# Holding one down product back across ScalarE's exponentials, moving its squares to the middle of a step, and one scan step in three with its spread product later

## The chip, the cores and the metric

The kernel runs on one core of one Trainium2 chip. The metric is the device time of one execution in microseconds (us); each time given is the median of some executions, and the profile is of one more execution.

## What is computed

The input is 4 sequences of 1024 tokens with 128 features. Three blocks follow each other, each on the layer norm of its input: half a mixture of experts, a selective state-space mixer, and half a mixture of experts again with the same weights.

```python
x = x + 0.5 * ffn(layernorm(x))
x = x + mixer(layernorm(x))
x = x + 0.5 * ffn(layernorm(x))

# ffn: 64 experts of 88 inner rows, 8 of them per token, and a shared one of 176 rows
rw = route(x)                       # sigmoid scores, 4 of 8 groups, top 8, normed, times 2.5
out = sum_e rw[:, e] * ((silu(x @ Wg[e].T) * (x @ Wu[e].T)) @ Wd[e].T) + shared(x)

# mixer: 128 channels, 64 states per channel
left, right = split(x @ W_up + b_up)
xc = silu(causal_conv3(left)); delta = softplus(xc @ W_delta + b_delta)
Bm, Cm = xc @ W_B + b_B, xc @ W_C + b_C
h[t] = exp(delta[t] * A) * h[t-1] + delta[t] * Bm[t] * xc[t]
y[t] = sum_n h[t] * Cm[t];  out = ((y + D_skip * xc) * silu(right)) @ W_down + b_down
```

## The kernel before

The 4096 tokens are 8 blocks of 512. The experts' inner rows are packed into 46 tiles of 128 (`TILES`), each computed for all tokens of a block, with the routing weight of a row multiplied in. One block of one of the two expert layers is a *job*; there are 16 (`JOBS`), so 736 tiles (`SLOTS`). All five engines walk through the same list of 736 slots, one tile in each, and everything else is laid between the tiles by tables that are made before the program is built.

For one tile TensorE makes the gate rows (three f16 matmuls: high and low halves) and the up rows (three more), `gate_up`. ScalarE makes `silu_g` from the gate rows (line 819), VectorE multiplies it with the up rows into `hid` (line 973), GpSimd multiplies by the routing weights `rw` (line 1132), and TensorE makes the *down product* (`down`, f32, which the profile shows as two matmuls `bank<-hid,wd`) `LAG` = 3 tiles later. `downs_at(slot)` says which down products stand behind a slot's gate and up rows. The results of gate and up products go round a ring of 4 PSUM banks (`RING`). So the gate product of tile t needs the silu of tile t-2, and the up product of tile t needs the `hid` product of tile t-2.

The mixer's scan runs beside this. The 64 states are 16 sets of 4 (`SETS`); one set of one block is a *step* (`MACROS` = 128 of them, on slots 66 to 671), and a step takes 4 or 5 slots (`macro_start`). `IN_MACRO[slot]` is (step, place s in it, its length n). In a step VectorE makes four inflows (`dbx`, lines 993 and 996) and four scans (line 1007): two of each ahead of the product of the step's first tile, the last pair of inflows and scan 2 behind that of its second, scan 3 behind that of its third. VectorE's inflows read the PSUM bank `SPREAD`, which TensorE fills by one product per step (`spread`, `bank<-bs,states_sb`); it may do so only when scan 3 of the step before is done, and stands behind the last slot of the step before. GpSimd multiplies the states by C (line 1143), and TensorE folds the four terms into the output (`add`, `bank<-arena,fold`) behind the down product of the next step's second tile. ScalarE makes the four decay factors of the *next* step (`decays`, line 811, Exp) ahead of the silu of a step's first tile. The exponential and the silu are in different table sets, so this costs it a table load before (line 843) and after (line 859). They stand at the slots `EXPONENTIALS`.

Two more chains are laid in by tables. `PREPARE` holds the steps of the next job: two turned products and their copies (`TURN1`, `TURN2`), the sums of squares (`SQUARES`, line 685: an ACTIVATE and a read of the accumulator per 128 columns), `RSTD` among the exponentials, `SCALE`, `BACK`, `SPLIT` (line 727), and 23 pieces of routing on VectorE, which `pieces` lays at the first and the fourth slot of steps with `room`. `MIXER` holds the same for the next block of the mixer (`LN_TURN`, `LN_SQUARES`, ... `CONV`, `DELTA`, `BC`). `product_at` puts the extra products only on slots in the middle of a step: s = 2 of 4, s = 2 or 3 of 5. The squares and the split had no such rule.

Of the kernel before, what the change touches and what calls it, by code (L numbers as in the profile page):

```python
# [19 lines left out]
WAYS = 4  # L20
# [37 lines left out]


def macro_start(m):  # L60
    return FIRST_SLOT + (LAST_SLOT - FIRST_SLOT) * m // MACROS

# [7 lines left out]
for _m in range(MACROS):  # L70
    _n = macro_start(_m + 1) - macro_start(_m)
    for _s in range(_n):
        IN_MACRO[macro_start(_m) + _s] = (_m, _s, _n)

EXTRA = {"first job": 10, "first block": 52, "first decays": 60, "last job": LAST_SLOT + 9}
# [15 lines left out]
def exponentials_at(slot):  # L91
    return min(s for s in EXPONENTIALS if s >= slot)


# [39 lines left out]
for _j in range(1, NJOBS):  # L134
    _layer, _blk = JOBS[_j]
    _last = _j == NJOBS - 1
    if not _last:
        ROUTED[_j] = next(s for s in range(_j * TILES - 2, 0, -1) if s not in TAKEN and
                          IN_MACRO.get(s, (0, 2, 5))[1:] in ((2, 4), (2, 5)))
        TAKEN.add(put(PREPARE, ROUTED[_j], _j, ROWS_OUT))  # L140
    _at = max(SPLITS[_j - 1] + 3, ROUTED[_j - 1] - 10, MIXED_AT[_blk] + 2 if _layer else 0) if _j > 1 else ROUTED[0] - 1
    _later = 1 if 1 < _j < NJOBS - 1 else 0
    _at = put(PREPARE, product_at(_at), _j, TURN1)
    put(PREPARE, _at + _later, _j, SQUARES, 0)
    _at = put(PREPARE, product_at(_at + (2 if 1 < _j < NJOBS - 2 else 1)), _j, TURN2)
    put(PREPARE, _at + _later, _j, SQUARES, 1)
    if _j == 1:
        put(PREPARE, ROUTED[0], 0, ROWS_OUT)
    _exp = put(PREPARE, exponentials_at(max(_at + 1 + _later, ROUTED[_j - 1] - 2)), _j, RSTD)
    SCORED[_j] = put(PREPARE, _exp + (3 if _j > 2 else 4), _j, TANH)  # L150
    put(PREPARE, _exp + 2, _j, SCALE)
    _at = put(PREPARE, product_at(_exp + 3), _j, BACK)
    SPLITS[_j] = put(PREPARE, max(_at + 2, (_j - 1) * TILES + 1), _j, SPLIT)
    longer((_j + 1) * TILES + LAG - 1, 68)
# [7 lines left out]
for _n in range(NBLK):  # L162
    if _n == 0:
        _steps = {LN_TURN: 49, LN_SQUARES: 50, LN_RSTD: EXTRA["first block"], LN_SCALE: 53, LN_BACK: 54, LEFT: 55, RIGHT: 55, TAP: 55,
                  CONV: 56, CONV_X: 57, DELTA: 58, EXPS: EXTRA["first decays"], BC: 62}
    else:
        _summed = (JOBS.index((0, _n)) + 1) * TILES + LAG - 1
        _steps = {LN_TURN: product_at(max(macro_start(SETS * (_n - 1) + 1), _summed + 3))}
        _steps[LN_SQUARES] = _steps[LN_TURN] + 1
        _steps[LN_RSTD] = exponentials_at(_steps[LN_SQUARES] + 1)  # L170
        _steps[LN_SCALE] = next(s for s in range(_steps[LN_RSTD] + 2, SLOTS)
                                if SCALE not in [step for _, step, *_ in PREPARE.get(s, ())])
        _steps[LN_BACK] = product_at(_steps[LN_SCALE] + 1)
        _steps[LEFT] = product_at(_steps[LN_BACK] + 2)
        _steps[RIGHT] = product_at(_steps[LEFT] + 1)
        _steps[TAP] = _steps[RIGHT]
        _steps[CONV] = next(s for s in range(_steps[TAP] + 1, SLOTS) if IN_MACRO[s][1:] in ((3, 5), (4, 5)))
        _steps[CONV_X] = _steps[CONV] + 3
        _steps[DELTA] = product_at(_steps[CONV_X] + 1)
        _steps[BC] = product_at(_steps[DELTA] + 1)  # L180
        _steps[EXPS] = exponentials_at(max(macro_start(SETS * (_n - 1) + 12), _steps[BC] + 1))
# [53 lines left out]
def downs_at(slot):  # L235
# [8 lines left out]
    if i in late:  # L244
        return tuple(j * TILES + k for k in late[i])
    return (slot - LAG,) if slot >= LAG else ()


# [5 lines left out]
def macaron(nc, x_in, w_up, w_delta, w_bc, w_down, vecs_in, a_log, gate_wt, gate_bias,  # L254
            weights_in, wd_in, states_in, fold_in, eye_in, centre_in, out):
    ctx = ExitStack()
    with ctx:
# [250 lines left out]
        def _(pe):  # L508
# [73 lines left out]

            def gate_up(t):
                j, i = divmod(t, TILES)
# [5 lines left out]
                for w, name, ready in ((wg, "g", s_g), (wu, "u", s_u))[0:2 if i != MERGED else 1]:  # L590
# [3 lines left out]
                    mm(dst, wh, lo, False, False)  # L594
                    mm(dst, wl, hi, False, True).then_inc(ready, 1)

            def down(t):
# [47 lines left out]
            for t in range(SLOTS + LAG):  # L645
                if t < SLOTS:
                    gate_up(t)
                    for what in PREPARE.get(t, ()):
# [7 lines left out]
                    if t in MIXES:  # L656
                        project(MIXES[t])
                for d in downs_at(t):
                    if d in (0, TILES // 2):
# [7 lines left out]
                if m is not None:  # L667
                    if s == 1 and m:
                        add(m - 1)
                    if s == n_slots - 1 and m < MACROS - 1:  # L670
                        spread(m + 1)

        @block.scalar
        def _(act):
# [128 lines left out]

            def decays(u):
                n, q = divmod(u, SETS)
                if q == 0:
                    act.wait_ge(s_rep[n % 2], 16 * (n // 2 + 1))
                for c in range(WAYS):
                    if u >= D_RING:
# [27 lines left out]
            for t in range(SLOTS):  # L837
# [4 lines left out]
                if t in EXPONENTIALS:  # L842
# [11 lines left out]
                    if first:  # L854
                        act.wait_ge(s_aneg, 2)
                        decays(0)
                    if m is not None and s == 0 and m < MACROS - 1:
                        decays(m + 1)
                    act.preload_act_table_set("silu_and_others")  # L859
# [377 lines left out]
```

## Time and profile before

| | before |
|---|---|
| median of 3 executions | 1967.06 us (1965.59 to 1969.25) |
| the profiled execution | 1968.86 us |
| its span in the profile | 1967.1 us |
| busy: TensorE, VectorE, GpSimd, ScalarE | 1888.9, 1632.1, 1629.2, 1298.3 us |
| slots 66 to 671, in which the steps run | 168 to 1816 us |

The profiled execution took 1.8 us more than its span. Busy time is the union of an engine's instructions. In the rows, PE is TensorE, DVE VectorE, ACT ScalarE and POOL GpSimd; `<-` in square brackets names what ended the idle time of the engine before the row. A matmul row's duration runs to its modelled end, so it overlaps the next one: what a matmul costs the engine is the distance of the starts. Rows of the timeline are merged where like instructions follow each other (x2, x4).

### The profile page before, as it was taken

What the parts mean: (1) busy time and instruction counts of PE and PEld (TensorE: products, weight loads), DVE (VectorE), ACT (ScalarE), POOL (GpSimd) and SP (SyncE); (2) the same over time, 40 slices, a digit from 0 to 9 for tenths busy, and PEclk for the clock granted to TensorE, in tenths of its full rate; (3) what the DMA queues carried; (4) which work ended last, traced back from release to release, by engine and by line L of the source; (5) the groups of instructions that cost most, each with busy time, mean ns of one, the idle gap of its engine ahead of it and who ended that gap; (6) DMA issues with size and microseconds to landing.
All of it is one profiled execution on the core that took longest, in us unless ns stands there. A gap on an engine that the chain in (4) does not pass through costs nothing. (4 is left out here: it accounts for less than half of the span.)

```text
span 1967.1 us, 25087 instructions
## 1 busy us (share of the span) xinstructions
PE 1888.9 (96%) x7752; PEld 800.2 (41%) x7752; DVE 1632.1 (83%) x2407; ACT 1298.3 (66%) x2177; POOL 1629.2 (83%) x1621
## 2 busy tenths in 40 slices
PE   9999999999999999999989999899999999999999
PEld 4443434344333443434434434344343333333444
DVE  5737898889998989988989899898998988988533
ACT  6456777767667776676777766777677667665422
POOL 3647989988898999878989999789898898889555
PEclk9999999999999999999999999999999999999999
DMA  6002002000020002000200020002000020010000
GB/s 250 1 1 75 22 22 81 22 22 22 26 71 22 26 20 79 22 22 27 76 22 28 22 75 23 22 27 66 32 22 22 27 75 27 17 30 14 1 6 6
DMA packets 30423, 72.59 MB, mean 37 GB/s; under 512 B 4688, under 2 KB 5456, under 8 KB 27856
## 3 DMA queue, kind: packets, MB, share of 16 engines
q1 hardware_dynamic: 30288, 70.98, 11.2%
q8 instruction: 61, 1.00, 0.2%
q14 instruction: 74, 0.61, 0.1%
HBM read 62.58 MB, written 8.39 MB: 36 GB/s over the span
## 5 line engine op out<-in xcount | busy, mean ns | idle before, releaser
L1132 POOL TENSOR_TENSOR hid<-hid,rw 128x512 f32<-128x512 f32 x704 | 890.8, 1278 | 166.6 <-DVE hid L973 112.8
L819 ACT ACTIVATE silu_g<-bank 128x512 f32<-128x512 f32 x736 | 426.1, 596 | 557.7 <-PE bank L510 550.8
L510 PE MATMUL bank<-hid,wd 128*128 128x512 f32 x1472 | 755.4, 598 | 3.9 <-POOL hid L1132 3.7
L1143 POOL TENSOR_TENSOR arena<-arena 128x512 f32<-128x512 f32 x512 | 653.2, 1276 | 102.2 <-DVE arena L1007 48.5
L973 DVE SCALAR_TENSOR_TENSOR hid<-bank,silu_g 128x512 f32<-128x512 f32 x736 | 489.7, 680 | 258.6 <-PE bank L510 134.3
L510 PE MATMUL bank<-xh,wg_high 128*128 128x512 f16 x1472 | 440.5, 381 | 27.1 <-ACT silu_g L819 24.4
L510 PE MATMUL bank<-xh,wu_high 128*128 128x512 f16 x1440 | 430.2, 380 | 23.8 <-DVE hid L973 21.5
L1007 DVE TENSOR_TENSOR_SCAN arena<-arena,carry,bank 128x512 f32<-128x512 f32 x256 | 327.1, 1278 | 6.8
L510 PEld LDWEIGHTS bank<-hid,wd 128*128 128x128 f32 x1472 | 272.3, 190 | 141.0 <-issue 42.0
L811 ACT ACTIVATE arena<-arena,a_neg 128x512 f32<-128x512 f32 x512 | 327.3, 709 | 1.7 <-DVE arena L1007 0.5
L1007 DVE TENSOR_TENSOR_SCAN arena<-arena,bank 128x512 f32<-128x512 f32 x256 | 311.7, 1218 | 6.6
L510 PEld LDWEIGHTS bank<-xh,wg_high 128*128 128x128 f16 x1472 | 133.1, 98 | 451.6 <-issue 280.4
L510 PE MATMUL bank<-xh,wg_low 128*128 128x512 f16 x736 | 279.7, 380 | 0.0
L510 PE MATMUL bank<-xh,wu_low 128*128 128x512 f16 x720 | 273.6, 380 | 0.0
L510 PEld LDWEIGHTS bank<-xh,wu_high 128*128 128x128 f16 x1440 | 135.3, 98 | 209.3 <-DVE hid L973 55.4
L993 DVE TENSOR_TENSOR bank<-bank,arena 128x512 f32<-128x512 f32 x256 | 178.6, 698 | 33.9 <-PE bank L510 28.3
L859 ACT ACT_TABLE_LOAD x132 | 169.4, 1283 | 2.3
L843 ACT ACT_TABLE_LOAD x132 | 169.4, 1283 | 2.3
L996 DVE TENSOR_TENSOR bank<-bank,arena 128x1024 f32<-128x1024 f32 x128 | 156.6, 1223 | 0.1
L510 PE MATMUL bank<-arena,fold 128*32 128x512 f32 x1024 | 136.4, 605 | 0.0
L510 PEld LDWEIGHTS bank<-xh,wg_low 128*128 128x128 f16 x736 | 72.2, 98 | 87.4 <-issue 0.8
L510 PEld LDWEIGHTS bank<-xh,wu_low 128*128 128x128 f16 x720 | 70.6, 98 | 85.5 <-issue 0.8
(114 smaller groups left out, 912.6 us busy)
## 6 DMA issues: line engine op xcount, KB each, us to landing
arena<-bc_rows SPq DMA_DIRECT2D x128, 256.0 KB, 3.5
arena<-delta_rows SPq DMA_DIRECT2D x8, 1024.0 KB, 5.6
arena<-dx_rows SPq DMA_DIRECT2D x8, 1024.0 KB, 7.5
arena<-weights_in SPq DMA_DIRECT2D x11, 512.0 KB, 11.6
wd<-wd_in SPq DMA_DIRECT2D x2, 1472.0 KB, 13.1
delta_rows<-m_sq SPq DMA_DIRECT2D x32, 64.0 KB, 1.7
dx_rows<-m_cent SPq DMA_DIRECT2D x32, 64.0 KB, 1.7
bc_rows<-bc_sb SPq DMA_DIRECT2D x8, 256.0 KB, 2.0
```

Of the source, the lines that this page charges most:

```text
L510: return pe.matmul(dst, lhsT, rhs, start=start, stop=stop)
L811: act.activation(decay[WAYS * (u % D_RING) + c], rep[n % 2][c], ACT.Exp, scale=a_neg[:, c * SETS + q:c * SETS + q + 1]).then_inc(s_dec, 1)
L819: act.activation(silu_g[to, t % S_RING * BLK:(t % S_RING + 1) * BLK], bank[of, at(("g", t)), :], ACT.Silu, scale=1.0 / WS).then_inc(s_silu, 1)
L843: act.preload_act_table_set("natural_log_exp_and_others")
L859: act.preload_act_table_set("silu_and_others")
L973: dve.scalar_tensor_tensor(hid[rows, t % H_RING * BLK:(t % H_RING + 1) * BLK], bank[rows, at(("g" if both else "u", t)), :], 1.0 / WS if i ...
L993: dve.tensor_tensor(INFLOW, SPREAD, rep[n % 2][WAYS + c], ALU.mult).then_inc(s_dbx, 1)
L996: dve.tensor_tensor(bank[:, 6:8, :], SPREAD.unsqueeze(1).broadcast_to([P, 2, BLK]), pair, ALU.mult)\
L1007: dve.tensor_tensor_scan(state[WAYS * (u % U_RING) + c], decay[WAYS * (u % D_RING) + c], INFLOW if c < WAYS - 1 else SPREAD, carry[:, q, c ...
L1132: pool.tensor_tensor(h, h, rw[:, j % 2 * BLK:(j % 2 + 1) * BLK], ALU.mult).then_inc(s_hid, 1)
L1143: pool.tensor_tensor(s, s, c_row[u % C_RING], ALU.mult).then_inc(s_term, 1)
```

## The change

Five things change together; the number of products, exponentials and scans stays as it was, and line numbers behind 57 grow by 29 to 46.

1. **`HELD`.** At 90 of the 127 boundaries between steps the down products near it are laid differently: none behind the slot two ahead of the boundary, the one that belonged there behind the next slot, and so on by one, and two behind the second tile of the new step. The other 37 boundaries, near the start of a job, stay as they were.
2. **`LATE_SPREADS`.** Behind each of the steps with 4 slots (34) the spread product moves from the end of the step to between the gate and the up product of the next slot.
3. **`calm_at`.** The squares of job and mixer, the split, and the mixer's scale go to slots s = 2 of 4, or 2 or 3 of 5. Before, 10 pairs of a job's squares and 5 fours of the mixer's stood in the last slot of a step.
4. **`macro_starts`.** The first step of each block, and each step in which a job's sum is added to `x`, gets 5 slots; in exchange a neighbour gets 4. There are 34 steps of 4 and 94 of 5 as before, and 5 starts differ. Steps 0, 48, 64 and 112 go from 4 to 5.
5. **`decays(u, sets)`.** Of a step's four decay factors ScalarE makes 0 and 1 a step ahead, and 2 and 3 in the same block of exponentials as 0 and 1 of the next step. At the first step that is six instead of eight.

```diff
+def macro_starts():
+    n = [(LAST_SLOT - FIRST_SLOT) * (m + 1) // MACROS - (LAST_SLOT - FIRST_SLOT) * m // MACROS for m in range(MACROS)]
+    sums = {(j + 1) * TILES + LAG - 1 for j in range(NJOBS)}
...
+        full = [m % SETS == 0 or any(starts[m] + s in sums for s in range(n[m])) for m in range(MACROS)]
+        for m in range(MACROS):
+            if full[m] and n[m] == 4:
+                k = next(k for d in range(1, SETS) for k in (m - d, m + d) if 0 <= k < MACROS and n[k] == 5 and not full[k])
+                n[m], n[k] = 5, 4
...
+LATE_SPREADS = {macro_start(m): m for m in range(1, MACROS) if macro_start(m) - macro_start(m - 1) == 4}
...
+def calm_at(slot):
+
+    while slot in IN_MACRO and IN_MACRO[slot][1:] not in ((2, 4), (2, 5), (3, 5)):
+        slot += 1
+    return slot
...
-    put(PREPARE, _at + _later, _j, SQUARES, 0)
+    put(PREPARE, calm_at(_at + 1) if _later and _at + 1 == calm_at(_at + 1) else _at, _j, SQUARES, 0)
...
-    SPLITS[_j] = put(PREPARE, max(_at + 2, (_j - 1) * TILES + 1), _j, SPLIT)
+    SPLITS[_j] = put(PREPARE, calm_at(max(_at + 2, (_j - 1) * TILES + 1)), _j, SPLIT)
...
-        _steps[LN_SQUARES] = _steps[LN_TURN] + 1
+        _steps[LN_SQUARES] = calm_at(_steps[LN_TURN] + 1)
...
+HELD = {}
+for _m in range(1, MACROS):
+    _at = macro_start(_m)
+    _slots = range(_at - 2, _at + 2)
+    if all(s % TILES > 10 and downs_at(s) == (s - LAG,) for s in _slots):
+        HELD.update({_at - 2: (), _at - 1: (_at - 2 - LAG,), _at: (_at - 1 - LAG,), _at + 1: (_at - LAG, _at + 1 - LAG)})
...
                     mm(dst, wl, hi, False, True).then_inc(ready, 1)
+                    if between is not None and name == "g":
+                        spread(between)
...
-                    gate_up(t)
+                    gate_up(t, LATE_SPREADS.get(t))
...
-                for d in downs_at(t):
+                for d in HELD.get(t, downs_at(t)):
...
-                    if s == n_slots - 1 and m < MACROS - 1:
+                    if s == n_slots - 1 and m < MACROS - 1 and t + 1 not in LATE_SPREADS:
                         spread(m + 1)
...
-                        decays(0)
-                    if m is not None and s == 0 and m < MACROS - 1:
-                        decays(m + 1)
+                        decays(0, (0, 1))
+                    if m is not None and s == 0:
+                        decays(m, (2, 3))
+                        if m < MACROS - 1:
+                            decays(m + 1, (0, 1))
```

What TensorE runs around the boundary between step 56 (4 slots) and step 57 (first slot 335), from the last lines of slot 333 to the down product of slot 335. Before:

```order
L510 MATMUL bank<-hid,wd 128x512
L510 MATMUL bank<-xh,wg_high 128x512 x2
L510 MATMUL bank<-xh,wg_low 128x512
L510 MATMUL bank<-xh,wu_high 128x512 x2
L510 MATMUL bank<-xh,wu_low 128x512
L510 MATMUL bank<-hid,wd 128x512
L510 MATMUL bank<-bs,states_sb 128x512
L510 MATMUL bank<-xh,wg_high 128x512 x2
L510 MATMUL bank<-xh,wg_low 128x512
L510 MATMUL bank<-xh,wu_high 128x512 x2
L510 MATMUL bank<-xh,wu_low 128x512
L510 MATMUL bank<-hid,wd 128x512
```

And in the changed kernel at the same place:

```order
L552 MATMUL bank<-conv_x,w_bc_sb 128x512
L552 MATMUL bank<-xh,wg_high 128x512 x2
L552 MATMUL bank<-xh,wg_low 128x512
L552 MATMUL bank<-xh,wu_high 128x512 x2
L552 MATMUL bank<-xh,wu_low 128x512
L552 MATMUL bank<-hid,wd 128x512
L552 MATMUL bank<-xh,wg_high 128x512 x2
L552 MATMUL bank<-xh,wg_low 128x512
L552 MATMUL bank<-bs,states_sb 128x512
L552 MATMUL bank<-xh,wu_high 128x512 x2
L552 MATMUL bank<-xh,wu_low 128x512
L552 MATMUL bank<-hid,wd 128x512
```

Slot 333 has no down product now (the mixer's B and C product of block 4 has come to this slot from slot 329, which is another table's doing), slot 334 has the one of slot 333, and the spread has gone behind the gate product of slot 335. Then TensorE's second tile of step 57, slot 336, before:

```order
L510 MATMUL bank<-xh,wg_high 128x512 x2
L510 MATMUL bank<-xh,wg_low 128x512
L510 MATMUL bank<-xh,wu_high 128x512 x2
L510 MATMUL bank<-xh,wu_low 128x512
L510 MATMUL bank<-hid,wd 128x512
L510 MATMUL bank<-arena,fold 32x512 x4
```

and now:

```order
L552 MATMUL bank<-xh,wg_high 128x512 x2
L552 MATMUL bank<-xh,wg_low 128x512
L552 MATMUL bank<-xh,wu_high 128x512 x2
L552 MATMUL bank<-xh,wu_low 128x512
L552 MATMUL bank<-hid,wd 128x512 x2
L552 MATMUL bank<-arena,fold 32x512 x4
```

The down product that was held back stands here beside its neighbour. Last, what ScalarE runs ahead of step 84 (first slot 463), from the silu of slot 462 on. Before:

```order
L819 ACTIVATE silu_g<-bank 128x512
L727 ACTIVATE xh<-cent 128x512
L685 ACTIVATE m_cent,x_sum<-m_sq 128x128 x4
L689 ACTIVATE x_var<-x_sum,eps 128x4
L843 ACT_TABLE_LOAD
L677 ACTIVATE x_log<-x_var 128x4
L679 ACTIVATE x_rstd<-x_log 128x4
L811 ACTIVATE arena<-arena,a_neg 128x512 x4
L859 ACT_TABLE_LOAD
```

And now:

```order
L863 ACTIVATE silu_g<-bank 128x512
L887 ACT_TABLE_LOAD
L855 ACTIVATE arena<-arena,a_neg 128x512 x4
L905 ACT_TABLE_LOAD
L863 ACTIVATE silu_g<-bank 128x512 x3
L771 ACTIVATE xh<-cent 128x512
L729 ACTIVATE m_cent,x_sum<-m_sq 128x128 x4
L733 ACTIVATE x_var<-x_sum,eps 128x4
```

Split and squares have moved from ahead of the exponentials to behind the third silu of the step, and the logarithm that reads them to the next step's exponentials.

## Rows read from the trace of the kernel before

**Rows 1.** The page's first part: TensorE, busy us (share) and instructions.

```profile
PE 1888.9 (96%) x7752; PEld 800.2 (41%) x7752; DVE 1632.1 (83%) x2407; ACT 1298.3 (66%) x2177; POOL 1629.2 (83%) x1621
```

**Rows 2.** Waits of TensorE while the steps run: us in total, times, longest.

```profile
PE bank L510 <- DVE hid L973: 24.8, 32, 1.8
PE bank L510 <- ACT silu_g L819: 24.4, 24, 3.5
PE bank L510 <- DVE arena L1007: 15.3, 18, 3.7
PE bank L510 <- POOL hid L1132: 3.1, 7, 0.7
```

**Rows 3.** Waits of VectorE in the same stretch.

```profile
DVE hid L973 <- ACT silu_g L819: 99.0, 104, 2.2
DVE bank L993 <- PE bank L510: 28.3, 68, 1.6
```

**Rows 4.** The timeline around the boundary of steps 56 and 57: start, us, engine.

```profile
904.76 1.28 ACT L843 ACT_TABLE_LOAD   x1
...
906.06 2.56 ACT L811 ACTIVATE arena<-arena,a_neg 128x512 f32<-128x512 f32 x4
906.20 0.39 PE L510 MATMUL bank<-bs,states_sb 128*128 128x512 f16 x1 [0.58 <-DVE arena L1007]
...
907.07 0.59 PE L510 MATMUL bank<-xh,wu_high 128*128 128x512 f16 x2
907.72 1.02 PE L510 MATMUL bank<-hid,wd 128*128 128x512 f32 x2
908.58 0.59 PE L510 MATMUL bank<-xh,wg_high 128*128 128x512 f16 x2
908.64 1.28 ACT L859 ACT_TABLE_LOAD   x1
909.93 1.08 ACT L819 ACTIVATE silu_g<-bank 128x512 f32<-128x512 f32 x2
911.49 1.29 DVE L973 SCALAR_TENSOR_TENSOR hid<-bank,silu_g 128x512 f32<-128x512 f32 x2
912.48 0.59 PE L510 MATMUL bank<-xh,wu_high 128*128 128x512 f16 x2
...
915.15 0.67 DVE L973 SCALAR_TENSOR_TENSOR hid<-bank,silu_g 128x512 f32<-128x512 f32 x1
916.79 0.59 PE L510 MATMUL bank<-xh,wu_high 128*128 128x512 f16 x2
```

**Rows 5.** The timeline of step 84: squares ahead of the table load.

```profile
1250.78 0.30 ACT L685 ACTIVATE m_cent<-m_sq 128x128 f32<-128x128 f32 x1
...
1252.39 1.28 ACT L843 ACT_TABLE_LOAD   x1
...
1258.54 0.60 PE L510 MATMUL bank<-xh,wg_high 128*128 128x512 f16 x2 [3.50 <-ACT silu_g L819]
```

**Rows 6.** The timeline of step 118: VectorE's first product, and who waits.

```profile
1699.71 1.29 DVE L973 SCALAR_TENSOR_TENSOR hid<-bank,silu_g 128x512 f32<-128x512 f32 x2
...
1700.46 0.61 PE L510 MATMUL bank<-xh,wu_high 128*128 128x512 f16 x2 [1.32 <-DVE hid L973]
```

**Rows 7.** The timeline of steps 0 and 64, at the blocks' first steps.

```profile
168.12 5.01 ACT L811 ACTIVATE arena<-arena,a_neg 128x512 f32<-128x512 f32 x8
...
175.10 1.04 PE L510 MATMUL bank<-xh,wg_high 128*128 128x512 f16 x2 [2.89 <-ACT silu_g L819]
...
1005.69 0.39 PE L510 MATMUL bank<-bs,states_sb 128*128 128x512 f16 x1 [3.73 <-DVE arena L1007]
```

**Rows 8.** Stretches behind the waits at steps 0 and 84; PEclk is the granted clock.

```profile
175.00:181.00 6.00, 5.90 (x12) 2.17 (x13) 5.89 (x7) 1.26 (x4) 5.84 (x7) 0.50 0.00 0
...
1259.00:1262.00 3.00, 3.00 (x8) 1.17 (x7) 2.96 (x4) 1.76 (x5) 2.50 (x2) 0.62 0.00 0
```

**Rows 9.** Eight stretches that cover the steps, summed: busy us of each engine.

```profile
sum 1648.00, PE 1577.85 PEld 656.22 DVE 1479.93 ACT 1160.19 POOL 1454.95; mean PE 197.23 PEld 82.03 DVE 184.99 ACT 145.02 POOL 181.87
```

More of the change, by code:

```diff
@@ L57 @@
 RING, H_RING, S_RING, U_RING, C_RING, D_RING = 4, 6, 3, 2, 2, 2
+def macro_starts():
+    n = [(LAST_SLOT - FIRST_SLOT) * (m + 1) // MACROS - (LAST_SLOT - FIRST_SLOT) * m // MACROS for m in range(MACROS)]
+    sums = {(j + 1) * TILES + LAG - 1 for j in range(NJOBS)}
+    starts = []
+    for _ in range(4):
+        starts = [FIRST_SLOT + sum(n[:m]) for m in range(MACROS + 1)]
+        full = [m % SETS == 0 or any(starts[m] + s in sums for s in range(n[m])) for m in range(MACROS)]
[3 more added lines that the diff above has]
+                n[m], n[k] = 5, 4
+    return [FIRST_SLOT + sum(n[:m]) for m in range(MACROS + 1)]
+MACRO_STARTS = macro_starts()
 def macro_start(m):
-    return FIRST_SLOT + (LAST_SLOT - FIRST_SLOT) * m // MACROS
+    return MACRO_STARTS[m]
 LATE_SCANS = {1: 2, 2: 3}
@@ L143 @@
     _at = put(PREPARE, product_at(_at), _j, TURN1)
-    put(PREPARE, _at + _later, _j, SQUARES, 0)
+    put(PREPARE, calm_at(_at + 1) if _later and _at + 1 == calm_at(_at + 1) else _at, _j, SQUARES, 0)
     _at = put(PREPARE, product_at(_at + (2 if 1 < _j < NJOBS - 2 else 1)), _j, TURN2)
-    put(PREPARE, _at + _later, _j, SQUARES, 1)
+    put(PREPARE, calm_at(_at + 1) if _later and _at + 1 == calm_at(_at + 1) else _at, _j, SQUARES, 1)
     if _j == 1:
@@ L168 @@
         _steps = {LN_TURN: product_at(max(macro_start(SETS * (_n - 1) + 1), _summed + 3))}
-        _steps[LN_SQUARES] = _steps[LN_TURN] + 1
+        _steps[LN_SQUARES] = calm_at(_steps[LN_TURN] + 1)
         _steps[LN_RSTD] = exponentials_at(_steps[LN_SQUARES] + 1)
         _steps[LN_SCALE] = next(s for s in range(_steps[LN_RSTD] + 2, SLOTS)
-                                if SCALE not in [step for _, step, *_ in PREPARE.get(s, ())])
+                                if s == calm_at(s) and SCALE not in [step for _, step, *_ in PREPARE.get(s, ())])
         _steps[LN_BACK] = product_at(_steps[LN_SCALE] + 1)
@@ L581, in project, with gate_up @@
                 mm(dst, w_down_sb[:, :], y_sb[:, :]).then_inc(s_mix, 1)
-            def gate_up(t):
+            def gate_up(t, between=None):
                 j, i = divmod(t, TILES)
@@ L802, in softplus, with decays @@
                 act.activation(m_cent[:, :], m_cent[:, :], ACT.Ln, bias=1.0).then_inc(s_sp, 1)
-            def decays(u):
+            def decays(u, sets):
                 n, q = divmod(u, SETS)
@@ L807, in decays @@
                     act.wait_ge(s_rep[n % 2], 16 * (n // 2 + 1))
-                for c in range(WAYS):
+                for c in sets:
                     if u >= D_RING:
```

## The prediction

> **What bounds the kernel now.** I read the page's first part, then the waits of TensorE and of VectorE while the steps run, then timelines of single boundaries, then the sum over the steps' stretches. TensorE is busy 96% of the span [rows 1], but that leaves out how its matmuls overlap. In the timeline an up product starts at 907.07 and the down product behind it at 907.72, the next gate product at 908.58 [rows 4]: three f16 matmuls cost 0.65 us and a down product 0.86, while the rows say 0.59 and 1.02. One tile costs 2 x 0.65 + 0.86 = 2.16 us. A wait is shown too short for the same reason: an f16 matmul is drawn 0.38 us long and is worth 0.215, so each wait behind one is 0.165 us longer than its row says.
>
> The waits of TensorE while the steps run are four kinds [rows 2]: for a silu (24.4 us, 24 times), for VectorE's `hid` product (24.8, 32), for scan 3 ahead of the spread (15.3, 18), for GpSimd (3.1, 7). With 0.165 us more for each they are 28, 30, 18 and 4 us, 80 us together. That is what the change can work on. Nearly all stand around a boundary between two steps, and rows 4 show why. ScalarE loads a table at 904.76, makes four decays, loads again and starts the silu of the new step's first tile at 909.93: 5.17 us in which no silu is made. TensorE is two tiles ahead at most, so its up product at 912.48 needs the `hid` product that starts at 911.49. Here all fits. Where ScalarE starts late, or VectorE has routing pieces ahead of that product, it doesn't.
>
> VectorE is the second bound. It is busy 1480 of 1648 us in the steps [rows 9], 11.6 us of a mean step of 12.9, and of its idle time 99 us are waits for a silu and 28 for the spread [rows 3]. So it has room if the silu comes earlier, but not much.
>
> **What the hold does.** The down products near a boundary are only put in another order: up to the gate product of the third tile TensorE has the same work as before. What comes 0.86 us sooner are the gate and up products of the last tile and those of the new step's first two. So ScalarE gets into its exponentials 0.86 us earlier. How much TensorE gains depends on who was late.
>
> - ScalarE late. 24 waits [rows 2], and 90 of 127 boundaries are held: 17 waits, of a true mean of 1.18 us, some short and some longer than the 0.86. I take 0.65 each: 11 us.
> - VectorE late. 32 waits, 23 of them at held boundaries. An earlier silu is no help where VectorE comes late by its own work, as at 1699.71, where TensorE waits 1.32 us for it [rows 6]. It starts earlier only by what it had waited for the spread: 28.3 us in 68 waits [rows 3], 0.22 us per boundary. 23 x 0.22 = 5 us. Its bounds are 0 and 23 x 0.86 = 20.
> - GpSimd late. A held down product stands further behind its multiply: of 4 us I take 2.
>
> Together 18 us.
>
> What does a held slot cost? TensorE now comes to the up product of the last tile 0.86 us earlier and may find its bank still full. In rows 4 the product that frees it starts at 915.15 and ends at 915.82, and the up product stands at 916.79, in the changed order at 915.93. The margin is 0.1 us, so I take nothing here and keep it as a rival.
>
> The page "ScalarE: Activation LUTs" of the Trainium skill (What ACT_TABLE_LOAD costs) gives a switch of table sets as 1283 ns of load and about 1380 ns of drain. With the drains ScalarE's block would be 5.17 + 2.76 = 7.9 us, every boundary would wait, and the hold would give its full 0.86 us at all 90, 77 us. The rows have the load at 1.28 us and the next silu 0.01 us behind it [rows 4], so nothing of the drain is in the sum.
>
> **Squares and split out of the last slot.** At step 84 four squares begin at 1250.78, the table load comes at 1252.39 instead, and TensorE waits 3.50 us for the silu [rows 5]. The last slot of a step held ten pairs of squares, about 0.8 us each, and five fours of 1.6 us. About 0.4 us of a delay is hidden in a boundary that is otherwise free, and the hold covers 0.86 more where there is one. So the pairs give nothing beyond the line above, and of the fours the one at step 84 (not held) gives most of 3.5 us. Behind its wait the granted clock was 0.62 on average over 3 us, the lower level of 1.2 GHz for a part of them [rows 8], so 1.5 us more. I take 8 us: 5 here, 3 for the others. In their new place, behind the third silu, ScalarE waits for TensorE anyway; in a step of 4 it is the last slot but one, and some of the delay comes back. Bounds 3 and 14.
>
> **Late spread.** 18 waits for scan 3, 18 us in truth. The gate product (0.65 us) can now be done inside: at most 18 x 0.65 = 12 us. But what follows is VectorE's chain, which starts with scan 3 itself: it isn't a moment earlier, and TensorE meets it again at the second tile if that boundary is tight. I take a third, 4 us. Bounds 0 and 12.
>
> **First steps with 5 slots, and six decays at the start.** At step 0 ScalarE makes eight decays in 5.01 us and TensorE waits 2.89 us; then it ran with a clock of 0.50 in the whole stretch from 175 to 181 us [rows 7, 8], the lower level, which cost 3 us more. Two decays fewer are 1.25 us. If the shorter wait doesn't bring the lower clock, that is 4.3 us. Step 64 has a wait of 3.73 us for its last scan [rows 7]; one more tile before it fills 2.16 of them. With a little for steps 48 and 112 and less for their neighbours, which get shorter: 7 us. Bounds 2 and 9.
>
> **The split of the decays** moves two exponentials by one block and changes no block's length. Scans 2 and 3 come behind the silu of the first tile, so they can't wait for them: nothing.
>
> **The sum.** 18 + 8 + 4 + 7 = 37 us. But each us that TensorE wins must be kept up with by VectorE. At a mean step of 12.9 - 37 / 128 = 12.6 us its 11.6 us are 92%, and steps with routing pieces, like 118, are beyond that already; there the wait only moves to the next step. I take a quarter of the sum back, 10 us, and have 27. The profiled execution becomes 1968.9 - 27 = 1942 us; it lies 1.8 us above the median of the three runs, so the forecast for the median is 1967.1 - 27 = **1940 us**.
>
> **Rivals.**
>
> - *VectorE takes nearly all.* If its runs of full steps join up, TensorE's gains are spent on waits for `hid`. For it: rows 6, and 90% busy in the steps. Against it: 99 us of its idle time are waits for the silu, which the hold shortens. Gain 0 to 12 us, 1955 to 1967.
> - *More than the sum.* VectorE takes nothing back, its late boundaries gain as the others (+12), and the late spread keeps all its 12 us: 1967 - 37 - 12 - 8 = 1910 or so, 1903 to 1922.
> - *Slower: the emptied slot runs dry.* With no down product behind it, a slot gives TensorE 1.29 us before the up product of the last tile, and VectorE's product of the step's third tile comes two long operations behind the second. If it is late by 0.4 us on average, the wait is new at the 90 - 30 = 60 held boundaries where none was before: 24 us lost. With only 12 us gained otherwise, as in the first rival, the time is 1979. It decides from 0.2 us of lateness on; rows 4 say 0.1 us early for one boundary, with a slack that other boundaries may not have.
> - *ScalarE's block is late at every boundary*, as with drains at the table loads. 90 x 0.86 = 77 us and 19 from the other parts: 1871. The free boundary in rows 4 speaks against it.
>
> **Chances.** As forecast (gain of 12 to 45 us) 0.62; more 0.12; VectorE takes nearly all 0.12; slower by the emptied slot 0.11; every boundary 0.03. Measurement tells 0.2%, 4 us, from no change. Of the third case half is faster by more than that, and a small part of the fourth is within it: faster 0.83, same 0.07, slower 0.10. The range for 8 in 10 reaches from 1914 to 1968, which leaves out the slower case and most of the gains above 53 us. The likeliest case alone is 1922 to 1955.
>
> **What would show it.** In the changed kernel's trace: TensorE's waits for a silu fall from 24.4 us to below 10; those for `hid` stay near 20 and are the largest; the waits for a scan ahead of the spread fall below 9; VectorE's waits for a silu fall from 99 to about 50 us; no wait of over 3 us at steps 0, 64 and 84, and a full clock behind the first and the last of them. The forecast is wrong if TensorE's waits for `hid` grow by as much as the others fall (first rival), or if they grow ahead of the up product of a step's last tile (third).

## The result, and the profile after

| | before | changed |
|---|---|---|
| median of 4 executions | 1968.15 us | 1945.94 us (1944.34 to 1947.06) |
| ratio of the runs, 95% interval | | 0.9887 [0.9871, 0.9903] |
| profiled execution, span | 1968.86, 1967.1 us | 1946.54, 1944.7 us |
| steps (slots 66 to 671) | 168 to 1816 us | 167 to 1794 us |

The change gains 22.2 us (19 to 25), where 27 were forecast; the time lies in the range and 6 us above the forecast. All but 0.8 us of it is gained while the steps run. One execution of e1, below, had a mean granted clock of 0.886 and took 2105.94 us; no ratio counts it. TensorE's busy time, from the page's first part, answers to [rows 1]:

```profile
PE 1881.9 (97%) x7752; PEld 799.4 (41%) x7752; DVE 1641.7 (84%) x2407; ACT 1295.0 (67%) x2177; POOL 1630.6 (84%) x1621
```

The same count of instructions, and 7 us less busy. Up to 5 us of that is the clock (below); the rest lies in how rows are drawn, since each wait that is gone takes its 0.165 us of drawn overhang with it. Then TensorE's waits while the steps run (us in total, times, longest), which answer to [rows 2]:

```profile
PE bank L552 <- DVE hid L1019: 25.7, 36, 1.8
PE bank L552 <- ACT silu_g L863: 12.3, 14, 1.7
PE bank L552 <- POOL hid L1178: 5.9, 7, 1.6
PE bank L552 <- DVE arena L1053: 5.7, 9, 1.1
```

and VectorE's, which answer to [rows 3]:

```profile
DVE hid L1019 <- ACT silu_g L863: 66.2, 79, 2.2
DVE bank L1039 <- PE bank L552: 23.5, 47, 1.6
```

With the 0.165 us that each TensorE row leaves out, waits for a silu fell from 28 to 15 us and those for a scan from 18 to 7; those for the `hid` product went from 30 to 32 and those for GpSimd from 4 to 7. Together 80 became 61; with two small kinds, for VectorE's `x` and `bs`, all waits of TensorE in the steps went from 83 to 64.5 us. The rest is clock. Before, TensorE ran at its lower level, 1.2 GHz, for 13.7 us of the steps: 6.8 from 174.3, 3.4 from 884.3 and 3.4 from 1259.7 us on. Now it does so for 3.4 us, from 1242.9 on. Half of such a stretch is lost at most, so this gives up to 5 us. Added up, 18.5 and 5 are 2 us more than the 21.5 us that the steps became shorter. The same sum fits the runs below: the steps' time less the true waits and less half of the time at the lower clock is 1559 to 1562 us in every kernel but e12. The stretches behind the waits at steps 0 and 84 answer to [rows 8] (the last figures are granted clock, DMA share, GB/s):

```profile
1242.00:1246.00 4.00, 3.76 (x9) 1.46 (x10) 3.96 (x6) 1.99 (x11) 4.00 (x4) 0.61 0.00 0
175.00:181.00 6.00, 5.43 (x23) 1.98 (x21) 5.93 (x9) 4.14 (x6) 5.84 (x8) 1.00 0.00 0
```

At step 0 the clock stays full now. The timeline there:

```profile
173.04 0.60 PE L552 MATMUL bank<-xh,wg_high 128*128 128x512 f16 x2 [1.67 <-ACT silu_g L863]
```

1.67 us of wait where there were 2.89, and full clock behind it. By the first gate product of slot 70 the changed kernel has won 5.2 us on the steps' start (9.67 us from slot 66 to 70, before 14.85). But 3.6 of these are gone again by slot 80, spent on four waits for VectorE and GpSimd, the longest this one:

```profile
192.95 0.39 PE L552 MATMUL bank<-bs,states_sb 128*128 128x512 f16 x1 [1.08 <-DVE arena L1053]
```

Here is the boundary of steps 56 and 57 again, which answers to [rows 4]:

```profile
891.38 1.28 ACT L887 ACT_TABLE_LOAD   x1
891.58 0.59 PE L552 MATMUL bank<-xh,wg_high 128*128 128x512 f16 x2
...
892.32 0.39 PE L552 MATMUL bank<-bs,states_sb 128*128 128x512 f16 x1
...
893.10 0.60 PE L552 MATMUL bank<-xh,wu_high 128*128 128x512 f16 x2 [0.39 <-DVE bs L995]
...
895.91 1.88 PE L552 MATMUL bank<-hid,wd 128*128 128x512 f32 x4
896.55 1.08 ACT L863 ACTIVATE silu_g<-bank 128x512 f32<-128x512 f32 x2
897.72 1.06 PE L552 MATMUL bank<-arena,fold 128*32 128x512 f32 x8
898.28 1.28 DVE L1019 SCALAR_TENSOR_TENSOR hid<-bank,silu_g 128x512 f32<-128x512 f32 x2
898.72 0.61 PE L552 MATMUL bank<-xh,wg_high 128*128 128x512 f16 x2
```

The distance to look at is the one from the silu of the new step's first tile to the third tile's gate product, which needs it. It is 2.17 us now (896.55 to 898.72). Before, the silu stood at 909.93 [rows 4] and the gate product here:

```profile
911.82 0.60 PE L510 MATMUL bank<-xh,wg_high 128*128 128x512 f16 x2
```

That is 1.89 us, so this boundary has only 0.28 us more room, not 0.86: the B and C product that came to slot 333 gives ScalarE two copies ahead of the last silu, and its table load comes late for it. With the hold alone, below, nothing of the kind disturbs it. Behind the second tile stand the two down products, drawn as one row (`x4`), and the fold. The spread waits for nothing, since its scan ends while the gate product runs; the up product behind it waits 0.39 us for the moved B and C product's work on VectorE.

### The profile page after: what moved, and what is told of

Same layout as the page of the kernel before. It is cut to its first block and busy times, and to the rows that moved or that the text cites. A ratio compares the mean times of both kernels' runs of the same rounds, so it can differ in the third digit from the quotient of the medians.

```text
span 1944.7 us, 25096 instructions
## 1 busy us (share of the span) xinstructions
PE 1881.9 (97%) x7752; PEld 799.4 (41%) x7752; DVE 1641.7 (84%) x2407; ACT 1295.0 (67%) x2177; POOL 1630.6 (84%) x1621
## 3 DMA queue, kind: packets, MB, share of 16 engines
q1 hardware_dynamic: 30288, 70.98, 11.2%
## 5 line engine op out<-in xcount | busy, mean ns | idle before, releaser
L552 PE MATMUL bank<-hid,wd 128*128 128x512 f32 x1472 | 740.2, 597 | 6.7 <-POOL hid L1178 6.5
```

The lines of the kernel that those rows point to most:

```text
L552: return pe.matmul(dst, lhsT, rhs, start=start, stop=stop)
```

## Experiments

Each kernel was run in 3 to 5 rounds beside the kernel before on the same chip; ratios are to that. The changed kernel's ratio, 0.9887, is the one to compare with; 0.0005 is 1 us. Each ratio is known to about 0.0014, so two can be told apart from about 0.002 (4 us) on. The time at the lower clock differs too: 3.4 us in the steps of the changed kernel's trace, 10.2 in those of e1 and e6, 6.8 in those of e2, e3 and e4, 3.4 in e5 and e9, none in e10 to e12, and each 3.4 us costs up to 1.7. Executions of one kernel differ in it as well: beside e5 the kernel before took 1965.56 us at a mean granted clock of 0.999 and 1972.2 at 0.995. So what e1 to e4 lost is split by their traces: true waits grew by 6.0, 2.6, 7.4 and -0.3 us, and the clock cost 3.4, 1.7, 1.7 and 1.7 more. Whether these stretches at the lower clock belong to the kernels or to the executions that were profiled is open.

| kernel | median us | ratio, 95% interval | against the changed kernel |
|---|---|---|---|
| changed | 1945.94 | 0.9887 [0.9871, 0.9903] | |
| e1 without the hold | 1956.14 | 0.9935 [0.9921, 0.9948] | +9.4 |
| e2 without the late spread | 1950.35 | 0.9908 [0.9895, 0.9922] | +4.1 |
| e3 squares and split as before | 1953.27 | 0.9922 [0.9909, 0.9936] | +6.9 |
| e4 old starts of the steps | 1948.54 | 0.9901 [0.9887, 0.9914] | +2.8 |
| e5 decays in one piece | 1945.93 | 0.9889 [0.9874, 0.9904] | +0.4 |
| e6 the hold alone | 1959.55 | 0.9955 [0.9942, 0.9967] | +13.4 |
| e7 before, light routing | 1956.07 | 0.9934 [0.9921, 0.9948] | |
| e8 changed, light routing | 1931.24 | 0.9811 [0.9798, 0.9825] | -15.0 |
| e9 pair behind the third tile | 1963.26 | 0.9974 [0.9964, 0.9983] | +17.1 |
| e10 routing behind the first product | 1955.12 | 0.9938 [0.9926, 0.9951] | +10.0 |
| e11 hold at 97 boundaries | 1945.39 | 0.9891 [0.9877, 0.9904] | +0.8 |
| e12 the fold between the pair | 1949.22 | 0.9905 [0.9888, 0.9921] | +3.5 |

The last column is the difference of the ratios times 1968 us.

### Each part taken back (e1 to e5)

```diff
-    if all(s % TILES > 10 and downs_at(s) == (s - LAG,) for s in _slots):
+    if False:                                    # e1
-LATE_SPREADS = {macro_start(m): m for m in range(1, MACROS) if macro_start(m) - macro_start(m - 1) == 4}
+LATE_SPREADS = {}                                # e2
-    SPLITS[_j] = put(PREPARE, calm_at(max(_at + 2, (_j - 1) * TILES + 1)), _j, SPLIT)
+    SPLITS[_j] = put(PREPARE, max(_at + 2, (_j - 1) * TILES + 1), _j, SPLIT)      # e3, squares and scale alike
-    return MACRO_STARTS[m]
+    return FIRST_SLOT + (LAST_SLOT - FIRST_SLOT) * m // MACROS                    # e4
-                        decays(m, (2, 3))
-                            decays(m + 1, (0, 1))
+                            decays(m + 1, (0, 1, 2, 3))                           # e5, and all of step 0 first
```

> The changed kernel without the held down products; all else as changed. If the hold is the largest part, as the prediction's sum has it (18 of 37 us, 13 after what VectorE takes back), this runs 10 to 16 us slower than the changed kernel, near 1958 us, with TensorE's waits for a silu back at about 20 us (12 with the hold). Rival, that VectorE takes the hold's gain: within 4 us of the changed kernel, 1942 to 1950.

> The changed kernel with every spread at the end of its step, as before. The prediction's 4 us (3 after what is given back): 1949 us. Rival, that the spread behind the gate product gives all of its 0.65 us at the 18 waits: 1956 us or more. A third, that it costs at the 34 places where nothing waited: below 1945.

> The changed kernel with squares, split and scale where they stood. By the prediction's 8 us (6 after what is given back): 1952 us, and a wait of about 3.5 us for a silu near step 84 with a lower clock behind it. Rival, that the hold covers these delays and step 84 has a lower clock either way: 1946 to 1948.

> The changed kernel with the old starts of the steps, so 4 slots for steps 0, 48, 64 and 112; six decays at the first step stay. By the prediction, 2 to 4 us slower than the changed kernel: 1949 us; the wait for the last scan in step 64 is back at about 3 us. Rival, that the neighbours which get 4 slots pay as much: 1946 us.

> The changed kernel with all four decays of a step made one step ahead, as before. The prediction gives the split only the two exponentials fewer at the first step: 1947 to 1948 us (and a lower clock at step 0 if its wait gets long again). Rival, that the hold needs the split, because the decays that start 0.86 us earlier now wait for scan 3 of the step before: 1951 us or more, and ScalarE's waits for VectorE's scans of 10 us or more in sum.

The costs of taking back add up to 23.6 us, about the whole: hold 9, squares and split 7, late spread 4, starts 3, split of the decays none. The late spread's 4 is at the edge of what can be told, and the starts' 3 is below it, with no more waiting in e4's trace (64.2 us in truth, 64.5 in the changed kernel). The sum is loose, too, as an error in the changed kernel's ratio enters it five times. A firmer check needs no such reference: all parts but the hold gain 12.8 us (e1 against before) and the hold alone 8.9 (e6, below), together 21.7 of 22.2. So the hold and the rest add up. The forecast's order of hold, squares and late spread was right, the first steps came out smaller than their 7; and e5 rules out that the hold needs the split.

Without the hold (e1) TensorE's waits are

```profile
PE bank L552 <- DVE hid L1019: 33.4, 45, 2.6
PE bank L552 <- ACT silu_g L863: 16.4, 19, 1.7
...
PE bank L552 <- DVE arena L1053: 1.5, 5, 0.4
```

Beside the other parts the hold takes away more waits for `hid` (33.4 to 25.7) than for a silu (16.4 to 12.3): squares and split had already removed many of the latter. And it adds waits for a scan (1.5 to 5.7). In e2, with every spread at its step's end, one sees what the late spread gains and what it hands on:

```profile
PE bank L552 <- DVE hid L1019: 19.3, 31, 1.3
PE bank L552 <- DVE arena L1053: 15.2, 19, 1.8
```

The late spread takes 9.5 us off the waits for a scan (15.2 to 5.7), and 6.4 of it come back as waits for `hid` (19.3 to 25.7). They come back at the up product of the third tile, which needs the first tile's `hid`: 11.8 us stand there in e2 and 18.1 in the changed kernel. That leaves 3 to 4 us, and e2 measures 4. In e3 the waits for a silu are 18.3 us in 18, with one of 3.5 us as before.

### The hold alone, and where its work is given back (e6, e9)

e6 is the kernel before with `HELD` and nothing else; with the old starts that is 89 boundaries. e9 gives the held product back one tile later:

```diff
-        HELD.update({_at - 2: (), _at - 1: (_at - 2 - LAG,), _at: (_at - 1 - LAG,), _at + 1: (_at - LAG, _at + 1 - LAG)})
+        HELD.update({_at - 2: HELD[_at - 2][0:1] if _at - 2 in HELD else (), _at - 1: (_at - 2 - LAG,), _at: (_at - 1 - LAG,),
+                     _at + 1: (_at - LAG,), _at + 2: (_at + 1 - LAG, _at + 2 - LAG)})
```

> The kernel before with the hold alone (old spreads, squares, starts and decays). If the parts add up, it gains what its removal costs, 10 us: 1958 us. Rival, that the hold and the late spread need each other (in steps of 4 the spread waits 0.86 us longer with an empty slot ahead of it): 1962 us or more, with TensorE's waits for a scan above 18 us.

> The changed kernel, but the held down product is given back behind the third tile of the new step, not the second. The gate and up products near the boundary start as early as in the changed kernel, only the work that covers the exponentials is 0.86 us shorter again. If the hold works because there is more TensorE work between the last tile's gate product and the third tile's, all of its 10 us is lost: 1954 to 1958 us, and TensorE's waits for silu and hid return to about 16 and 33 us. Rival, that it is enough that ScalarE starts earlier, wherever the held product goes: 1945 to 1949 us, waits as in the changed kernel.

In e9 a step of 4 slots has no slot left for that, so there the product is carried on over the next boundary. TensorE's waits with the hold alone:

```profile
PE bank L552 <- DVE arena L1052: 21.3, 21, 3.7
PE bank L552 <- DVE hid L1018: 17.8, 24, 1.8
PE bank L552 <- ACT silu_g L863: 14.8, 14, 3.5
```

Against [rows 2] the silu's fell by 9.6 us on their rows and 11.2 in truth, which is the forecast's 11 us; those for `hid` by 7.0 (8.3); GpSimd's rose by 1.9 (1.7), those for `x` by 1.2 (1.5); and those for a scan rose by 6.0 (6.5), from 15.3 to 21.3. The boundary of steps 56 and 57 in e6 shows that last one plainly:

```profile
897.78 1.27 DVE L1052 TENSOR_TENSOR_SCAN arena<-arena,carry,bank 128x512 f32<-128x512 f32 x1
...
899.10 0.39 PE L552 MATMUL bank<-bs,states_sb 128*128 128x512 f16 x1 [1.44 <-DVE arena L1052]
...
901.98 1.08 ACT L863 ACTIVATE silu_g<-bank 128x512 f32<-128x512 f32 x2
...
905.59 0.61 PE L552 MATMUL bank<-xh,wg_high 128*128 128x512 f16 x2
```

1.44 us, where it was 0.58 before [rows 4]: 0.86 more, one down product. With an empty slot ahead of it TensorE comes to the spread that much sooner, and scan 3 doesn't. The room from the silu to the third tile's gate product is 3.61 us here, where it was 1.89: 0.86 from the held product and 0.86 from the longer wait. That answers e6's two theories: the parts add up (9 us alone, 9 beside the others, the forecast's 1958 against 1959.55), though the waits for a scan did rise above 18; what they cost is already in the 9. All the rise is at the steps of 4 slots, from 14.3 us in 15 waits to 20.4 in 18; at the steps of 5 it is 0.9 us in 3, as before.

e9 decides between cover and early start. The gate and up products near a boundary are as early as in the changed kernel, but TensorE has a down product less ahead of the third tile:

```profile
PE bank L553 <- DVE hid L1020: 38.4, 48, 2.6
PE bank L553 <- ACT silu_g L864: 18.5, 22, 1.7
PE bank L553 <- POOL arena L1190: 4.4, 4, 1.9
```

All the hold's gain is lost and 8 us more: 1963 against 1956 without a hold. The early start alone is worth nothing; what counts is how much TensorE has to do between the last tile's gate product and the third tile's. The 8 us more were in neither theory. By the rows they are longer waits for `hid` than in e1 (38.4, there 33.4), for a silu (18.5, there 16.4), for a scan (4.0, there 1.5) and new ones of the fold for GpSimd (4.4); why they grow isn't shown.

### Is VectorE's routing the bound? (e7, e8, e10)

```diff
-                        make().then_inc(s_vec, 1)
+                        if not r:
+                            make().then_inc(s_vec, 1)
+                        else:
+                            dve.tensor_scalar(denom[:, :], denom[:, :], 1.0, None, ALU.mult).then_inc(s_vec, 1)
```

> The kernel before, but of the 23 routing operations of jobs 1 to 15 each is replaced by one on 128x4 values, so the routing weights are not computed; semaphores and places stay. VectorE loses about 12 us of work per job, 180 us in sum. If VectorE is late at half of the waits, this alone gains 20 to 35 us: 1935 to 1950. If it isn't, less than 10 us.

> The changed kernel with the same light routing. My theory, that VectorE's own work ends what the change can give: its step from the light kernel before is larger than 22 us, about 30, and TensorE's waits for the hid product are under 10 us: 1905 to 1920. Rival, that the change gives all it can already: 22 us or less below the light kernel before.

Neither kernel computes the routing weights of jobs 1 to 15, so only their times are of use. The light routing gains 13 us before the change and 15 after it. The change itself is worth 24.8 us with it (1956.07 to 1931.24) and 22.2 without; with 3 us of uncertainty on each, these two can't be told apart. The 13 us lie between what e7's two theories gave. But the edit took far less from VectorE than its expectation counted: 180 us were expected there, and VectorE's busy time fell from 1632.1 to 1598.4 us before and from 1641.7 to 1611.2 us after, some 32 us. What stands in the place of a routing instruction works on 4 numbers per partition, and VectorE's groups of e8 show what it takes (busy us, mean ns, idle before):

```profile
L938 DVE TENSOR_SCALAR denom<-denom 128x4 f32<-128x4 f32 x345 | 135.4, 393 | 11.2 <-ACT route L782 0.7
```

So this pair can't say how much would be left with a VectorE that is far less loaded. What it does say is a slope: 32 us off VectorE bring 13 to 15 us, nearly half. That part of VectorE's work is on the path, more than I had allowed for, be it by its own products or by GpSimd, which waits for the same pieces. In e8 TensorE's waits for `hid`, which my theory had under 10 us, are 15.0 in 27:

```profile
PE bank L552 <- DVE hid L1022: 15.0, 27, 1.3
PE bank L552 <- ACT silu_g L863: 12.5, 14, 1.7
```

10.7 of the 25.7 us are gone with a fifth of what was to be taken away; those for a silu stand as they were (12.3 and 12.5).

e10 lays the first routing piece of a step behind the first `hid` product instead of ahead of it:

```diff
                         dbx(m, c)
                         scan(m, c)
+                prod(t)
+                if gap:
                     for j, step, *part in PREPARE.get(t, ()):
                         if step == ROUTE:
                             prepare(j, step, *part)
-                prod(t)
```

> The changed kernel with VectorE's first routing piece of a step behind the hid product of the step's first tile instead of ahead of it. The largest wait left is TensorE's for that product (25.7 us, 36 times); 16 of these were shown by the light routing to hang on routing in part. If the piece ahead of it is what is late there: 1938 to 1943 us and waits for hid of 12 to 18 us. Rival, that GpSimd, which stands aside for the piece, is held up longer and the states' products and the fold come late: 1948 us or more, with more waits for GpSimd.

It is 10 us slower. TensorE's waits for `hid` aren't shorter in sum (27.7 us in 41), but they stand elsewhere. At the third tile's up product, where the first tile's `hid` is late, they fell from 18.1 us in 23 to 3.0 in 5: the piece ahead of that product is what was late there, as supposed. At the last tile of the steps of 5 they rose from 4.1 us in 7 to 18.7 in 26, as here:

```profile
1677.38 0.60 PE L552 MATMUL bank<-xh,wu_high 128*128 128x512 f16 x2 [1.38 <-DVE hid L1019]
```

VectorE has the same work in the step, and now the third tile's product is the late one. Besides, the waits of GpSimd, which stands aside for each piece, are longer; first its wait for the pieces in e10, then the same one in the changed kernel:

```profile
POOL arena L1190 <- DVE route L939: 39.6, 21, 3.6
```

```profile
POOL arena L1189 <- DVE route L939: 25.3, 18, 2.5
```

So the rival given there holds in part: GpSimd is held up, and TensorE waits for it more often (8.2 us in 12, in the changed kernel 5.9 in 7). Of the 8 us more that TensorE waits in truth, about 3 are for GpSimd and 3 for `hid`.

### Attempts at more (e11, e12)

```diff
-    if all(s % TILES > 10 and downs_at(s) == (s - LAG,) for s in _slots):
+    if all(s % TILES > 7 and downs_at(s) == (s - LAG,) for s in _slots):         # e11
...
+                pair = t - 1 in HELD and IN_MACRO[t][1] == 1                     # e12
...
+                    if pair and d == t - 1 - LAG:                                # behind down(d)
+                        add(IN_MACRO[t][0] - 1)
...
-                    if s == 1 and m:
+                    if s == 1 and m and not pair:
                         add(m - 1)
```

> The changed kernel with the hold at 97 boundaries instead of 90 (those whose slots start with the eighth tile of a job). At 10 us for 90 held boundaries, 7 more give 0.8 us: 1945 us, no difference that can be told. Rival, that boundaries near a job's start, where TensorE catches up on down products and waits longest, gain the full 0.86 us each: 1940 us.

> The changed kernel with the fold of the step before set between the two down products behind the second tile, so that the second of them stands about 1 us further behind GpSimd's product. TensorE's work ahead of the third tile stays the same, so the hold keeps its gain. If the second down product's waits for GpSimd (6 us in 7 waits) are the price of the pair: 1941 to 1944 us and waits for GpSimd's hid of 1 to 3 us. Rival, that the wait goes over to the fold, which needs GpSimd's last product of the states: 1945 to 1947 us, with waits for arena by GpSimd in its place.

e11 makes no difference. e12 takes the waits for GpSimd's `hid` away and gets as many for its states' product:

```profile
PE bank L552 <- POOL arena L1192: 4.9, 6, 1.7
...
PE bank L552 <- POOL hid L1181: 1.0, 3, 0.7
```

GpSimd is as late for the one as for the other. Yet all waits together are 3 us less in truth (61.2 and 64.5), and the clock is full throughout, so e12 should have won some 5 us; it won none. What ate them is TensorE's own stream:

```profile
897.64 1.02 PE L552 MATMUL bank<-hid,wd 128*128 128x512 f32 x2
898.59 1.06 PE L552 MATMUL bank<-arena,fold 128*32 128x512 f32 x8
899.59 1.12 PE L552 MATMUL bank<-hid,wd 128*128 128x512 f32 x2
900.55 0.59 PE L552 MATMUL bank<-xh,wg_high 128*128 128x512 f16 x2
```

The two down products and the fold take 2.91 us to the next gate product (897.64 to 900.55). In the changed kernel, with the fold behind both, they take 2.81 (895.91 to 898.72, above). Both are free of waits, and both figures are the medians of 83 and 84 boundaries: going from full-width products to the fold's narrow ones and back twice costs 0.10 us more. That is 8 us over these boundaries; the steps' remainder as worked out above, 1567 us, gives 6. The interval doesn't tell whether e12 is slower than the changed kernel. No kernel was found that beats the changed one.

## Why the prediction came out as it did

**The bound.** Right: TensorE with its waits around the boundaries. What remains is of the same kinds.

**The hold: 18 us forecast, 9 measured.** This is the term that was mis-sized most. Three of its entries have their measure in e6, where nothing else is changed. ScalarE late: 11 forecast, 11.2 measured. VectorE late: 5 and 8.3. GpSimd late: a gain of 2 forecast, a loss of 1.7 measured; the held product stands further behind its multiply, but the second of the pair stands no further than before, and it meets a GpSimd that is late. At step 77 of the changed kernel:

```profile
1151.10 2.50 POOL L1178 TENSOR_TENSOR hid<-hid,rw 128x512 f32<-128x512 f32 x2
...
1152.42 1.12 PE L552 MATMUL bank<-hid,wd 128*128 128x512 f32 x2 [1.57 <-POOL hid L1178]
```

The three together are 17.8 us, as forecast, but only because two of them are off by 3 or 4 us in opposite ways. And one entry was missing: 6.5 us of longer waits for scan 3. With it and the 1.5 for `x` 9.8 us are left, where e6 gained 8.9. (The entries lean on each other: TensorE comes later to the third tile where it waited longer for scan 3, so a part of the 11.2 and 8.3 was bought by the 6.5; how much isn't shown.) The prediction counted what the emptied slot does to the last tile's up product and not what it does to the spread behind it, though the rule for both stood in it: everything near the boundary comes 0.86 us sooner, the waits of TensorE too.

**The emptied slot runs dry.** The rival looked at the right slot and the wrong instruction. At the up products of a step's last tile the waits for `hid` are 1.6 us in 3 before, in e6 and in the changed kernel alike; the wait that grew is the spread's, at the steps of 4 slots only.

**Squares and split: 8 forecast, 7 measured.** The size is right, its make-up isn't. 5 us were to come from step 84. From the gate product of slot 463 to that of slot 480 the kernel before takes 51.9 us, e3 52.0 and the changed one 48.6, so step 84 gave 3.3. The other 4 us, where 3 were forecast, are in part the clock: e3's trace has 3.4 us at the lower level from 877.2 on, where the changed kernel's has none. At step 84 the wait of 3.50 us [rows 5] has become two, here in the changed kernel:

```profile
1240.56 0.60 PE L552 MATMUL bank<-xh,wg_high 128*128 128x512 f16 x2 [1.16 <-ACT silu_g L863]
...
1242.24 0.60 PE L552 MATMUL bank<-xh,wu_high 128*128 128x512 f16 x2 [0.86 <-DVE hid L1019]
...
1242.90 1.91 PE L552 MATMUL bank<-hid,wd 128*128 128x512 f32 x2
```

and the last line has the down products at half speed (1.91 us, with 1.02 in [rows 4]). A full clock behind that wait was forecast, and it isn't full.

**Late spread: 4 and 4.** Right in size, with a share of the clock in it, and by its mechanism: a third was kept, as e2 shows, 9.5 us less here and 6.4 more at the next meeting with VectorE's chain. That is the third tile's up product, not one of the second tile.

**First steps: 7 forecast, 3 measured by e4,** but e4 keeps the six decays. In e5 the eight decays are back with the 5 slots kept, and it costs nothing that can be told, although its trace has the wait of 2.89 us and the lower clock at step 0 again, for 3.4 us. It reaches slot 70 2.8 us behind the changed kernel and slot 80 only 0.3 behind: what the six decays win is made up within two steps. So of the 4.3 us forecast for step 0, won at first, 1.6 are left at slot 80; the sum left out that VectorE and GpSimd set the pace of the steps behind it. In place of the 3.7 us wait at step 64 there are four short ones in steps 64 and 65, 2.3 us together, and none at the neighbour that now has 4 slots; some 2 us were won there, as forecast. These 7 us were too much, most of it at step 0.

**The decays' split: nothing forecast, nothing measured.**

**A quarter taken back: 10 us forecast.** The parts were 37 us and are about 23.6; measured one by one beside the others they already hold what VectorE takes, and their sum is near the whole. So for parts measured in this way, nothing was left to take back: the 10 us covered for a hold that was 9 us too large and first steps that were 4 too large. That the forecast comes within 6 us of the result is luck to this extent. How much VectorE takes from the change beyond that stays open; the 2.6 us between e7 and e8's step and the change's are within the noise.

**The signs.** Held: no wait over 3 us at steps 0, 64 and 84, waits for a scan below 9 us (5.7), a full clock behind step 0. Missed: waits for a silu below 10 us (12.3), those for `hid` near 20 (25.7), VectorE's waits for a silu at about 50 (from 99.0 to 66.2), a full clock behind step 84. The first rival's sign stayed away: waits for `hid` grew by 2 us in truth while the other three kinds fell by 22.

## What to carry to other kernels

Where an in-order engine runs a fixed distance ahead of a stall of another, hold back work that nobody needs yet and give it back inside the stall: here one tile too late cost more than the hold had given (e9). All instructions ahead of the stall come sooner by the held amount, so look at each wait in that stretch, not only at the one that is to be covered. And a wait that is removed ahead of a chain that another engine sets can come back behind it: here a third of it was kept (e2), and moving VectorE's piece only moved the wait (e10). And before two kernels a few us apart are compared, look at how long each ran at the lower clock.

## What the runs showed of the hardware

The granted clock fell behind short waits too, to the lower of its two levels, 1.2 GHz. Before the change it was 0.50 behind a wait of 2.89 us and 0.62 on average behind one of 3.50 [rows 7, 8]; in the changed kernel it was 1.00 behind one of 1.67 us at step 0, but 0.61 behind two of 1.16 and 0.86 us at step 84. Nor does a longer wait always bring it: in the kernel before it stayed full behind the 3.73 us at step 64, and fell behind a wait of 1.82 us at 884.24:

```profile
884.30:887.70 3.40, 3.40 (x6) 1.25 (x7) 3.37 (x4) 0.25 (x1) 3.40 (x4) 0.50 0.00 0
1005.70:1009.10 3.40, 3.40 (x14) 1.56 (x15) 3.33 (x5) 2.75 (x4) 3.12 (x5) 1.00 0.02 5
```

In the changed kernel it stayed full behind two waits of 1.16 and 1.25 us at 870.79 and 872.86, close to the pair that brought it down at step 84. The length of the waits alone doesn't tell. I had counted such a loss at steps 0 and 84 as gone with the long waits; it is gone at one of them.

VectorE's small instructions are not cheap beside a busy GpSimd. The 345 in e8, all of one form, take between 142 and 2036 ns, with a median of 170 and a mean of 393. Two of them, of 692 and 1087 ns, stand at 908.35 us, where GpSimd works without a pause:

```profile
908.35 1.93 DVE L938 TENSOR_SCALAR denom<-denom 128x4 f32<-128x4 f32 x2
```

```profile
905.28 2.51 POOL L1181 TENSOR_TENSOR hid<-hid,rw 128x512 f32<-128x512 f32 x2
907.74 2.51 POOL L1192 TENSOR_TENSOR arena<-arena 128x512 f32<-128x512 f32 x2
```

The trace sorts all 345 by what GpSimd does meanwhile. The 180 during which it runs nothing take 142 to 173 ns. The 122 during at least 95% of which it is at work have a median of 850 ns and a longest of 2036. e7 shows the same: 194 of at most 172 ns, and 97 with a median of 911. So the stretching goes with GpSimd's work; it is part of why shortening VectorE's small instructions saved so little. That one causes the other was not tested by a run of its own.
